# The gates in pieces inside two other stages, and the first expert's weights loaded in the output stage

## The diff under test

The gate stage is gone. For image 0 its steps are spread over steps 22 to 37 of the output stage, one or two to a step, and for image 1 over two units of the expert stage in which image 0 is worked on: up to the sum of the exponentials in the first unit of image 0's first expert, from the pooled row on in the first unit of its second expert. The weighted sum over an image's 18 tiles moves from TensorE to POOL (35 operations on 128x256): two tiles a step in the output stage, all 18 in one block behind the split of the second unit in the expert stage. The first expert's weights are loaded from the output stage; the first matrix is split there, the second at the start of the expert stage, and the first group of tokens at the end of the output stage. Biases are loaded expert by expert. The last 16 and more steps of the output stage are written out instead of looped.

At three earlier places waits move across a change of stage: waits for stores (of q, k, v and of x1) stand with the readers, at the start of the next stage, and the clearing and filling of kl_z stands in the stage ahead of the landmarks, with the landmark keys made ahead of the landmark queries. The experts' tiles get fixed places in the memory that earlier tiles have used.

```diff
@@ -63,6 +63,10 @@
 
 NE, HID, TOPK = 8, 1024, 2
 HM = HID // P
+NX = B * TOPK
+W1, W2 = CH * HID, HM * D
+CHUNKS = GB - 2
+CW = (W1 + W2) // CHUNKS
...
-                sp.wait_ge(pad_stored, 96)
-                for s in range(2):
-                    sp.wait_ge(qk_stored[s], 64 * (NG // 2))
-                    sp.wait_ge(v_stored[s], 16 * (NG // 2))
...
+                for s in range(2):
+                    sp.wait_ge(k.qk_stored[s], 64 * (NG // 2))
+                    sp.wait_ge(k.v_stored[s], 16 * (NG // 2))
...
-                for c in range(TC):
-                    pool.wait_ge(x1_stored[c], 16 * TR)
...
+                for c in range(TC):
+                    sp.wait_ge(k.x1_stored[c], 16 * TR)
...
+                dve.wait_ge(kl_clear, 1)
+                dve.wait_ge(k_l_out, 1)
+                for h in range(HC):
+                    p0 = DH * h
+                    last = nc.vector.tensor_copy(k.kl_z[p0:p0 + DH, :, h, :], k.k_l[p0:p0 + DH, :, :])
...
+                nc.gpsimd.memset(k.kl_z[:, :, :, :], 0.0).then_inc(kl_clear, 1)
...
-                for m in range(2 * CH):
+                for m in LM_ORDER:
...
-                for m in range(2 * CH):
-                    act.wait_ge(lm_mm, m + 1)
+                for i, m in enumerate(LM_ORDER):
+                    act.wait_ge(lm_mm, i + 1)
                     to = k.q_l if m < CH else k.k_l
                     for b in range(B):
-                        nc.scalar.activation(to[:, b * CH + m % CH, :], banks[:, CH + m, b * LM:(b + 1) * LM], ACT.Identity,
+                        last = nc.scalar.activation(to[:, b * CH + m % CH, :], banks[:, CH + m, b * LM:(b + 1) * LM], ACT.Identity,
                                              bias=b_qk[:, m:m + 1], scale=(QK_SCALE if m < CH else 1.0) / LT)
+                    if i == CH - 1:
+                        last.then_inc(k_l_out, 1)
...
-                for h in range(HC):
-                    p0 = DH * h
-                    last = nc.vector.tensor_copy(k.kl_z[p0:p0 + DH, :, h, :], k.k_l[p0:p0 + DH, :, :])
-                last.then_inc(k_l_ready, 1)
...
-                pe.wait_ge(k_l_ready, 1)
...
+        g = Gate(k, sem, 0, banks[:, C_BANK, HEADS * OD:HEADS * OD + P], banks[:, C_BANK, HEADS * OD + P:])
+        w_hi_ready, y_hi_ready = sem("w_hi_ready"), sem("y_hi_ready")
+        GATE = TB + LAGS - 1
+        POOLED = 2
+        TURN = GATE + 2 + TB // POOLED
...
+                sp.dma_start(k.g_w[:, :, :], k.gate_w.rearrange("(j p) e -> p j e", p=P)).then_inc(k.gw_landed, 16)
+                sp.dma_start(k.g_b[:, :], k.gate_b.rearrange("(o e) -> o e", o=1)).then_inc(k.gw_landed, 16)
                 sp.wait_ge(w_landed, 32)
+                sp.wait_ge(k.gw_landed, 32)
+                sp.wait_ge(g.chosen_ready, 1)
+                sp.wait_ge(conv_added, TB)
+                chosen = read_choice(k, sp, 0)
+                load_first_weights(k, sp, 0, chosen)
+                load_second_weights(k, sp, 0, chosen)
+                sp.wait_ge(g.pooled, 2 * TB - 1)
+                load_biases(k, sp, 0, chosen)
...
+                    if GATE + 2 <= at < GATE + 2 + TB // POOLED:
+                        if at == GATE + 2:
+                            pool.wait_ge(y_kept, TB)
+                        gate_pool(k, pool, g, (at - GATE - 2) * POOLED, (at - GATE - 1) * POOLED)
                 pool.wait_ge(y_kept, NT)
+                pool.wait_ge(yt_copied, 3)
+                first = k.y_t[:, 0:CH, 0:GRP]
+                nc.gpsimd.tensor_copy(k.e_y_hi[0][:, :, :], first).then_inc(y_hi_ready, 1)
+                pool.wait_ge(y_hi_ready, 1)
+                nc.gpsimd.tensor_tensor(k.e_y_lo[0][:, :, :], first, k.e_y_hi[0][:, :, :].bitcast(F32), ALU.subtract).then_inc(k.first_y_ready, 1)
...
+                        if at == GATE:
+                            gate_turn_part(k, pe, g)
+                        if at == GATE + 1:
+                            pe.wait_ge(k.g_ones_ready, 1)
+                            gate_cast_top(k, pe, g)
+                        if at == GATE + 3:
+                            gate_cast_sum(k, pe, g)
+                        if at == TURN:
+                            gate_turn_pooled(k, pe, g)
+                        if at == TURN + 1:
+                            pe.wait_ge(k.gw_landed, 32)
+                            gate_logits(k, pe, g)
+                        if at == TURN + 3:
+                            gate_cast_weights(k, pe, g)
...
+                        if at == GATE:
+                            gate_top(k, dve, g)
+                        if at == GATE + 1:
+                            gate_negate(k, dve, g)
+                        if at == GATE + 3:
+                            gate_invert(k, dve, g)
+                        if at == TURN:
+                            gate_scale_pooled(k, dve, g)
+                        if at == TURN + 1:
+                            dve.wait_ge(k.gw_landed, 32)
+                            gate_shift(k, dve, g)
+                        if at == TURN + 3:
+                            gate_keep_weights(k, dve, g)
...
+                    if at == GATE - 1:
+                        dve.wait_ge(kept, TB)
+                        gate_part(k, dve, g)
+                    if at == TURN + 2:
+                        gate_choose(k, dve, g)
                 dve.wait_ge(kept, NT)
+                for c in range(CHUNKS // 2):
+                    part = slice(c * CW, (c + 1) * CW)
+                    dve.wait_ge(w_hi_ready, c + 1)
+                    nc.vector.tensor_tensor(k.e_w_lo[0][:, part], k.raw_w[:, part], k.e_w_hi[0][:, part].bitcast(F32), ALU.subtract).then_inc(k.e_w_first, 1)
...
+                    if at == GATE + 2:
+                        gate_exp(k, act, g)
+                    if at == TURN + 2:
+                        gate_exp_logits(k, act, g)
+                    if at in (NT + LAGS - 2, NT + LAGS - 1):
+                        c = at - NT - LAGS + 2
+                        act.wait_ge(k.e1_landed, 16)
+                        nc.scalar.copy(k.e_w_hi[0][:, c * CW:(c + 1) * CW], k.raw_w[:, c * CW:(c + 1) * CW]).then_inc(w_hi_ready, 1)
...
+def gate_part(k, dve, g):
+
+    k.nc.vector.tensor_reduce(k.g_part[:, :], g.scores, axis=AX.X, op=ALU.max).then_inc(g.part_ready, 1)
+
+
+def gate_turn_part(k, pe, g):
+
+    pe.wait_ge(g.part_ready, 1)
+    k.nc.tensor.transpose(g.turn[0:1, :], k.g_part[:, :], k.ident[:, :]).then_inc(g.part_turned, 1)
+
+
+def gate_top(k, dve, g):
+
+    dve.wait_ge(g.part_turned, 1)
+    k.nc.vector.tensor_reduce(k.g_top[:, :], g.turn[0:1, :], axis=AX.X, op=ALU.max).then_inc(g.top_ready, 1)
+
+
+def gate_cast_top(k, pe, g):
+
+    pe.wait_ge(g.top_ready, 1)
+    k.nc.tensor.matmul(g.columns(0, 1), k.g_ones[0:1, :], k.g_top[:, :], start=True, stop=True).then_inc(g.top_cast, 1)
...
+def gate_pool(k, pool, g, t0, t1):
+
+    for t in range(t0, t1):
+        y, w = k.y[:, g.b * TB + t, :], k.g_e[:, t:t + 1]
+        if t == 0:
+            pool.wait_ge(g.exp_done, 1)
+            k.nc.gpsimd.tensor_tensor(k.g_acc[:, :], y, w.to_broadcast([P, D]), ALU.mult).then_inc(g.pooled, 1)
+        else:
+            pool.wait_ge(g.pooled, 2 * t - 1)
+            k.nc.gpsimd.tensor_tensor(k.g_tmp[:, :], y, w.to_broadcast([P, D]), ALU.mult).then_inc(g.pooled, 1)
+            pool.wait_ge(g.pooled, 2 * t)
+            k.nc.gpsimd.tensor_tensor(k.g_acc[:, :], k.g_acc[:, :], k.g_tmp[:, :], ALU.add).then_inc(g.pooled, 1)
+
+
+def gate_turn_pooled(k, pe, g):
+
+    pe.wait_ge(g.pooled, 2 * TB - 1)
+    for j in range(CH):
+        last = k.nc.tensor.matmul(g.columns(2 + j, 1), k.g_acc[:, j * P:(j + 1) * P], k.g_ones[:, 0:1], start=True, stop=True)
+    last.then_inc(g.turned, 1)
+
...
+def gate_choose(k, dve, g):
+
+    nc, best, small = k.nc, k.g_best, k.g_small
+    dve.wait_ge(g.gate_exp, 1)
+    nc.vector.reciprocal(small[:, 1:2], small[:, 1:2]).then_inc(g.step, 1)
+    dve.wait_ge(g.step, 3)
+    nc.vector.tensor_scalar(k.g_logits[:, :], k.g_logits[:, :], small[:, 1:2], None, ALU.mult).then_inc(g.step, 1)
+    dve.wait_ge(g.step, 4)
+    nc.vector.max(best[:, :], k.g_logits[:, :]).then_inc(g.step, 1)
+    dve.wait_ge(g.step, 5)
+    nc.vector.max_index(k.chosen[:, g.b, :], best[:, :], k.g_logits[:, :]).then_inc(g.chosen_ready, 1)
+    nc.vector.tensor_reduce(small[:, 2:3], best[:, 0:TOPK], axis=AX.X, op=ALU.add).then_inc(g.step, 1)
+    dve.wait_ge(g.step, 6)
+    nc.vector.tensor_scalar(small[:, 2:3], small[:, 2:3], 1e-9, None, ALU.add).then_inc(g.step, 1)
+    dve.wait_ge(g.step, 7)
+    nc.vector.reciprocal(small[:, 2:3], small[:, 2:3]).then_inc(g.step, 1)
...
+def load_first_weights(k, sp, n, x):
+
+    sp.dma_start(k.raw_w[:, 0:W1].rearrange("p (j h) -> p j h", j=CH),
+                 k.w1[bass.ds(x, 1), :, :].rearrange("o (j p) h -> p (o j) h", p=P)).then_inc(k.e1_landed, 16)
+
+
+def load_second_weights(k, sp, n, x):
+
+    sp.dma_start(k.raw_w[:, W1:].rearrange("p (m d) -> p m d", m=HM),
```

(191 more changed lines are left out.)

258 lines of the change are left out of this document (54 added, 204 removed).

## The computation

```python
x = x + neighbourhood_attention(group_norm(x))            # 2 x 48 x 48 x 256, 8 heads, 7 x 7 window
t = tokens(x)                                              # 2 x 2304 x 256
t = t + nystrom_attention(layer_norm(t))                   # 128 landmarks, pseudo-inverse, 33-tap convolution of v
y = layer_norm(t)                                          # input of the experts
scores = y @ attn_w + attn_b
pooled = sum(y * softmax(scores, axis=1), axis=1)          # one row of 256 for an image
gates = softmax(pooled @ gate_w + gate_b)
g = the two largest gates of an image, divided by their sum
h = gelu(y @ w1[e] + b1[e])                                # 256 -> 1024, for the two chosen experts e only
out = t + sum over e of g[e] * gelu(h @ w2[e] + b2[e])     # 1024 -> 256
```

## Where the time went without the edit

| what | value |
|---|---|
| time, median of 3 runs | 1472.92 us (1472.03 to 1476.32) |
| time of the profiled execution | 1470.81 us |
| its span in the trace | 1469.3 us |
| busy: PE, PEld | 1327.2 us (90%), 1197.1 us (81%) |
| busy: DVE, ACT, POOL | 1001.7 us (68%), 721.9 us (49%), 369.8 us (25%) |
| mean granted TensorE clock | 0.949 |

### Profiler output for the unedited kernel

One profiled execution on the slowest core, in us unless ns is written; L12 is line 12 of the kernel. 1 busy time (PEld: TensorE's weight loads), 2 busy tenths in 40 slices (PEclk: granted clock), 3 DMA queues, 4 the chain that ended last, 5 costly groups with the idle time before them and its releaser, 6 DMA issues. The chain is left out here.

```text
span 1469.3 us, 32487 instructions
## 1 busy us (share of the span) xinstructions
PE 1327.2 (90%) x10746; PEld 1197.1 (81%) x10746; DVE 1001.7 (68%) x2274; ACT 721.9 (49%) x1932; POOL 369.8 (25%) x523
## 2 busy tenths in 40 slices
PE   3987999999799769989999899997599999999998
PEld 3986777777689669976668799995499999999998
DVE  5554999999699654457741588886466666666665
ACT  4454788888555335546531466663233333333332
POOL 2100222222212175002200355553122313123210
PEclk8897999999889979989999999998699999999999
DMA  7998778877121046024600000000400100200000
GB/s 220 278 353 271 243 257 271 259 267 251 59 60 49 15 172 187 0 70 113 163 10 0 5 0 1 2 0 1 130 1 0 58 23 22 79 1 1 12 22 32
DMA packets 100036, 145.39 MB, mean 99 GB/s; under 512 B 14170, under 2 KB 85658, under 8 KB 98402
## 3 DMA queue, kind: packets, MB, share of 16 engines
q1 hardware_dynamic: 88034, 106.16, 22.5%
q0 software_dynamic: 11904, 37.97, 9.1%
HBM read 98.23 MB, written 44.48 MB: 97 GB/s over the span
## 5 line engine op out<-in xcount | busy, mean ns | idle before, releaser
L2175 ACT ACTIVATE moe_hid<-banks,moe_b 128x384 f32<-128x384 f32 x192 | 111.2, 580 | 248.5 <-PE banks L121 247.3
L778 ACT ACTIVATE na_probs<-banks,na_neg_max 96x252 f32<-96x252 f32 x384 | 174.5, 461 | 41.9 <-DVE na_neg_max L715 37.6
L2213 DVE CAST moe_hid_hi<-moe_hid 128x384 fp32r<-128x384 f32 x192 | 97.0, 505 | 137.2 <-ACT moe_hid L2175 136.3
L120 PE MATMUL banks<-moe_w_lo,moe_hid_hi 128*128 128x256 f32 x576 | 163.9, 285 | 0.0
L119 PE MATMUL banks<-moe_w_hi,moe_hid_hi 128*128 128x256 f32 x576 | 163.8, 284 | 0.0
L121 PE MATMUL banks<-moe_w_hi,moe_hid_lo 128*128 128x256 f32 x576 | 162.1, 281 | 0.0
L119 PE MATMUL banks<-moe_y_hi,moe_w_hi 128*128 128x384 f32 x384 | 130.1, 339 | 11.6 <-DVE moe_w_lo L2242 10.4
L715 DVE TENSOR_REDUCE na_neg_max<-banks 96x2 f32<-96x504 f32 x192 | 125.2, 669 | 20.3 <-PE banks L642 19.8
L2215 DVE TENSOR_TENSOR moe_hid_lo<-moe_hid,moe_hid_hi 128x384 fp32r<-128x384 f32 x192 | 129.6, 675 | 6.7
L120 PE MATMUL banks<-moe_y_lo,moe_w_hi 128*128 128x384 f32 x384 | 131.6, 343 | 0.0
L121 PE MATMUL banks<-moe_y_hi,moe_w_lo 128*128 128x384 f32 x384 | 130.7, 340 | 0.0
(11 more groups left out here) (299 smaller groups left out, 3339.8 us busy)
## 6 DMA issues: line engine op xcount, KB each, us to landing
na_k<-k_parts SPq DMA_DIRECT2D x24, 672.0 KB, 7.8
k_w<-k_parts POOLq DMA_DIRECT2D x48, 288.0 KB, 7.1
na_v_w<-v_pad SPq DMA_DIRECT2D x96, 126.0 KB
q_parts<-qkv_qk SPq DMA_DIRECT2D x24, 384.0 KB, 3.6
k_parts<-qkv_qk SPq DMA_DIRECT2D x24, 384.0 KB, 4.1
na_q<-q_parts SPq DMA_DIRECT2D x24, 384.0 KB, 6.7
moe_raw_w<-in_w SPq DMA_DIRECT2D x8, 1024.0 KB
na_k<-k_parts POOLq DMA_DIRECT2D x12, 672.0 KB, 6.3
```

The costliest lines, as they stand in the source:

```text
L120: nc.tensor.matmul(out, left[0], right[1], start=False, stop=False)
L778: nc.scalar.activation(probs[:, p % 2, e, :], banks[0:QT, S_BANK + p, e * KEYS:(e + 1) * KEYS], ACT.Exp, bias=neg_max[:, c, h:h + 1], accu ...
L2175: nc.scalar.activation(hid[:, m % RAW, :], banks[:, H_BANK + m % 2, 0:GRP], ACT.Gelu, bias=b1[:, n, m:m + 1]).then_inc(h_act, 1)
L2213: nc.vector.tensor_copy(hid_hi[:, m % RING, :], hid[:, m % RAW, :]).then_inc(hid_hi_ready, 1)
```

## A guess before measuring

TensorE was taken to bound the kernel nearly everywhere, but to stand almost idle in the gap behind the output stage. Gain 33 us less loss 18 us left net 15 us: 1458 us, 1445 to 1467 us in 8 cases of 10.

## Timing with the edit

The edit hardly moved the run time (-0.38%).

The changed kernel takes 1471.51 us (median of 20 runs), the kernel before in the same comparison 1476.44 us. The ratio is 0.9962 with a 95% interval of 0.9947 to 0.9977: by this ratio faster by 5.6 us (3.4 to 7.8 us), not by 15.

The account below looks back on a forecast made before the run.

Parts of the forecast that it names:

- The gap closes by 26 us: Between the output stage's last transpose and the first expert product: that product comes at about 1023.5 us, 26 us earlier.
- The first bias no longer holds up ScalarE, 1.5 us: Start of the experts: the first bias, for which ScalarE waited, has landed by then, a gain of 1.5 us.
- The three moves across changes of stage bring 5.5 us: Stage changes: 2.5 us and 2 us off two stalls, 1 us off the start of the first attention.
- the two stalls of 5.17 us: TensorE's waits before the landmarks and the stage following the first attention: 2.5 us off one, 2 us off the other.
- POOL's pooling and the gate's steps cost the output stage 7 us: Output stage: pooling over nine steps costs 5 us after slack, image 0's gate pieces on TensorE and DVE 2 us.
- The small steps: Output stage: the gate's pieces for image 0 cost TensorE and DVE 2 us.
- Image 1's pooling and gate cost the experts 11 us: Experts: third unit waits 7 us behind pooling, 1 us for a lower clock, 3 us for image 1's gate pieces.
- Image 1's other pieces: Experts: the gate's pieces for image 1, apart from its pooling, cost TensorE and DVE another 3 us.
- The strongest way to end slower: At 1.3 us per pooling operation the output stage loses 24 us, the third unit 25 us: about 1491 us; slower 0.05.

## Looking back

### Why the prediction was wrong

The forecast was 15 us faster; measured were 5.6 us. The two steps that failed are what the moved work costs the stage it is moved to: in the experts the forecast put it at 11 us, and that stage grew by 16.1 us; in the output stage at 7 us, and it grew by 10.6 us. The parts of the forecast, in its own order:

- *The gap closes by 26 us.* Mostly right: 24.5 us. It took DVE's split of the first matrix at the price it had alone; next to POOL's split of the first tokens the two operations took 4.27 us, where the kernel before took 2.36 us.
- *The first bias no longer holds up ScalarE, 1.5 us.* Right in size: the first unit of the changed kernel takes 18.6 us from its first product to that of the second, 20.1 us before. Not all of it is the bias: TensorE's wait in that unit fell from 1.29 to 0.52 us, and the granted clock averaged 0.90 in it, 0.77 before.
- *The three moves across changes of stage bring 5.5 us.* Right in the sum, not in its parts. With them alone the kernel took 0.9959 of the time before (0.9936 to 0.9981), about 6 us. But of the two stalls of 5.17 us, from which 2.5 and 2 us were to go, the one ahead of the landmarks lost 4.1 us and the other 1.0 us; and the wait ahead of the first attention, from which 1 us was to go, lost 3.2 us, of which the runs do not show what the total kept.
- *POOL's pooling and the gate's steps cost the output stage 7 us.* Mis-sized: the stage grew by 10.6 us, 1.0 us of it ahead of the gate's work, where profiles differ by up to 3 us. The pooling itself came out near its price (5 us forecast; leaving 34 of its 35 operations out gave 5.4 us back), in part by luck: nine steps were to grow to 6.1 us, while six grew, to 5.76 us, and half of the cost lies in the one step behind them (8.32 us instead of 5.74), which the forecast did not have. The small steps, put at 2 us, left 4.2 us in the run without the pooling. The forecast did not look at where they fall: 3 us of it come in the drain at the end of the stage, where TensorE stopped for 1.46 us behind VectorE's row of small operations and few tiles were left to fill the stop.
- *Image 1's pooling and gate cost the experts 11 us.* This step failed most: the stage grew by 16.1 us although its start became 1.5 us cheaper. The order was foreseen (the third unit's tokens queue behind 35 operations of POOL, 28 us forecast, 29.0 us measured), and the size was not. The wait was 9.8 us instead of 7, since the pooling began 13.5 us after the stage's first product and not 12.5, POOL took 1 us more, and TensorE reached the third unit 1 us sooner. The lower clock behind it cost 2.8 us instead of 1 (1.9 to 2.8 us among the three profiles with this wait). Image 1's other pieces, put at 3 us, cost 7.5 us: TensorE waited 3.2 us for VectorE's row of small operations, and two units, 21.6 and 19.7 us long instead of 16.9, carry that and another stretch at the lower clock. With the last of these products moved one unit later the wait fell to 1.1 us, and the two units took 3.0 us less.
- *The strongest way to end slower: POOL at 1.3 us for each pooling operation, about 1491 us.* It did not come: the 35 operations took 29.0 us, 0.83 us each. The sum was also short: 24 and 25 us in place of 5 and 7 us make the change 22 us slower, about 1495 us.

The main cause of the outcome: 24.5 us were taken out of a stretch of 29.5 us in which TensorE worked for only 10.1 us, and 26.7 us (10.6 + 16.1) were put back into the two stages beside it, in which TensorE was busy nearly all the time (412.6 of 413.9 us in the experts before), since the moved work stood in the queues of engines ahead of what TensorE needed next. The largest single piece was not the work but its order. With the same pooling operations of image 1 cut into five pieces behind the splits, the kernel took 0.9845 of the time before (0.9803 to 0.9887), the wait of 9.8 us was gone, and the expert stage took 416.1 us instead of 430.0. What the change gained in the end is, within some 4 us, the gain of the three moves at changes of stage.

The rival, that POOL's pooling costs by slowing VectorE beside it, did not hold for the time of the expert stage: VectorE is slowed in either order (busy 281.2 us in the stage with the pieces, 275.0 us with the block), and without the block TensorE does not wait for POOL.

### What to carry to other kernels

Work that leaves a gap does not become free; it stands in line on some engine, so ask for each piece what waits behind it in that engine's own order and when TensorE wants that. Cut a long block on a helper engine into pieces that are shorter than the helper's lead, and put each behind the operation that feeds TensorE; here that took 12.6 us off two units of the expert stage. Price a stop of TensorE as the wait plus the stretch at the lower clock after it, and change one thing at a time: here a part worth 6 us hid that the rest was worth nothing.

### What the runs showed of the hardware

VectorE and POOL hold each other up. The row of small operations in image 1's gate (timeline of the changed kernel):

```profile
1169.68 1.89 POOL L2215 TENSOR_TENSOR e_y_lo<-xT_q_yt,e_y_hi 128x768 fp32r<-128x768 f32 x1 [0.19 <-POOL e_y_hi L2213]
1169.83 0.14 DVE L2070 RECIPROCAL g_small_rows<-g_small_rows 1x1 f32<-1x1 f32 x1
1170.01 1.58 DVE L2072 TENSOR_SCALAR g_small_rows<-g_small_rows 1x8 f32<-1x8 f32 x1
...
1172.49 0.22 DVE L2083 TENSOR_SCALAR g_small_rows<-g_small_rows 1x2 f32<-1x2 f32 x1
...
1172.76 0.37 PE L2089 MATMUL banks<-g_small_rows,g_ones 1*128 1x2 f32 x1 [3.21 <-DVE g_small_rows L2083]
```

An operation on eight numbers, 0.22 us in the gates of the kernel before, took 1.58 us and ended at 1171.59 us, just after POOL's split of 128x768 (1171.57 us); half of TensorE's 3.2 us wait is this one record. The Trainium skill, page "SBUF — State Buffer", section "SBUF: two separate sides", says that VectorE and GpSimd share one pair of ports as an exclusive lock, held for a whole instruction, and not as a split of bandwidth; VectorE takes the lock for an operation in a mode that uses both its ports, or with two SBUF inputs against a GpSimd operation that reads SBUF. The trace agrees with a lock: the delayed operation ends with the other engine's, while the reciprocal just ahead of it, on one number, took its usual 0.14 us beside the same split. The splits in the gap behind the output stage go the same way. VectorE's first ended at 1032.59 us, POOL's, which began at 1031.60 us, ended at 1034.25 us (1.66 us later; alone it takes 1.80 us), and VectorE's second, which began at 1032.51 us, ended at 1035.33 us (1.08 us after POOL's; in the kernel before it took 1.2 us).

The granted clock fell to 0.50 behind a stop of 9.8 us and also behind one of 3.2 us, and was back at 1.00 only 5.9 and 6.6 us after TensorE had begun again, which cost 2.8 us each time. The price is not fixed. With the last product of image 1's gate moved one unit later, the clock was back 4.0 us after the stop of 9.8 us, which then cost 1.9 us more; with image 1's pooling in pieces it was back 4.0 us after the stop of 3.2 us, which then cost 1.7 us more. The Trainium skill, page "TensorE: Matmul & The Clock Gate", section "What's actually happening", says that the throttled state is the default and activity releases it; the falls and the late returns agree with that.
